# Householder steps: the reflector's scalar ahead of its size, one tile's copy ahead, one column of p on GpSimd

## The edit

ScalarE copies the part of v_raw that lies in the tile without the leading element as soon as the column is there, and after `nb` makes only the other tile's part. GpSimd makes the second tile's element of p while both tiles take part; ScalarE makes one. VectorE's operations are the same ones in another order: `nb` is made ahead of `h`, the first product with the lead column ahead of `half_abs`, `rh` after `inb`; in the last 126 steps `vc` comes after the gain and `vp` after the next column.

```diff
@@ -546,7 +548,14 @@
                 pool.wait_ge(y_ready_, n)
                 nc.gpsimd.tensor_tensor(y_low[odd][:, ts], yc[odd][:, 0, ts], below[:, ts, lead],
                                         ALU.mult).then_inc(low_y_ready, 1)
+                if c0 < P:
+                    pool.wait_ge(nb_ready, n)
+                    pool.wait_ge(c_ready, n)
+                    nc.gpsimd.tensor_scalar(p_col[odd][:, 1:2], yc[odd][:, 1, 1:2], NB[:, j:j + 1], yc[odd][:, 0, 1:2],
+                                            ALU.mult, ALU.add).then_inc(p1_ready, 1)
                 pool.wait_ge(v_ready, n)
+                if c0 < P:
+                    pool.wait_ge(other_ready, n)
                 pool.wait_ge(rh_ready, n)
                 nc.gpsimd.tensor_scalar(v_half[odd][:, ts], v_raw[odd][:, ts], sc[odd][:, 7:8], 0.5, ALU.mult,
                                         ALU.mult).then_inc(vh_ready, 1)
@@ -607,8 +616,12 @@
             nc.scalar.activation(rsum_bc[:], banks[3][:, 0:N], ACT.Copy).then_inc(rsum_saved, 1)
             for j in range(STEPS):
                 k, c0, i = panel(j)
-                lead, t0, n, odd = j + 1, c0 // P, j + 1, j % 2
+                lead, t0, tl, n, odd = j + 1, c0 // P, (j + 1) // P, j + 1, j % 2
                 nb, rh = NB[:, j:j + 1], sc[odd][:, 7:8]
+                if t0 == 0:
+                    act.wait_ge(a_ready, n)
+                    nc.scalar.activation(v_raw[odd][:, 1 - tl:2 - tl], AE[:, 1 - tl, here_a(j):here_a(j) + 1],
+                                         ACT.Copy).then_inc(other_ready, 1)
                 act.wait_ge(floor_ready, n)
                 nc.scalar.activation(sc[odd][:, 0:1], sc[odd][:, 1:2], ACT.Sqrt).then_inc(root_ready, 1)
                 if i == 0 and k > 0:
@@ -616,18 +629,16 @@
                     act.wait_ge(ET_ready, k)
                     nc.scalar.activation(ET, banks[7][0:PK, :], ACT.Copy).then_inc(ET_saved, 1)
                 act.wait_ge(nb_ready, n)
-                for t in range(t0, T):
-                    ins = nc.scalar.activation(v_raw[odd][:, t:t + 1], I_[:, t, lead:lead + 1], ACT.Identity,
-                                               bias=AE[:, t, here_a(j):here_a(j) + 1], scale=nb)
-                ins.then_inc(v_ready, 1)
+                nc.scalar.activation(v_raw[odd][:, tl:tl + 1], I_[:, tl, lead:lead + 1], ACT.Identity,
+                                     bias=AE[:, tl, here_a(j):here_a(j) + 1], scale=nb).then_inc(v_ready, 1)
                 act.wait_ge(c_ready, n)
-                for t in range(t0, T):
-                    ins = nc.scalar.activation(p_col[odd][:, t:t + 1], yc[odd][:, 1, t:t + 1], ACT.Identity,
-                                               bias=yc[odd][:, 0, t:t + 1], scale=nb)
-                ins.then_inc(p_ready, 1)
+                nc.scalar.activation(p_col[odd][:, t0:t0 + 1], yc[odd][:, 1, t0:t0 + 1], ACT.Identity,
+                                     bias=yc[odd][:, 0, t0:t0 + 1], scale=nb).then_inc(p_ready, 1)
 
                 act.wait_ge(rh_ready, n)
                 act.wait_ge(v_ready, n)
+                if t0 == 0:
+                    act.wait_ge(other_ready, n)
                 act.wait_ge(ay_ready, n)
                 act.wait_ge(low_a_ready, n)
                 if i == 0 and k > 0:
@@ -1224,24 +1235,25 @@
                 at_sign = hh.n
                 dve.wait_ge(root_ready, n)
                 hh.post(V.reciprocal(inv_root, root))
-                got = hh.n
+                at_inv = hh.n
+                between(0)
                 hh.wait(at_sign)
                 hh.post(V.tensor_tensor(half_abs, alpha, sign, ALU.mult))
-                between(0)
-                hh.wait(got)
+                at_half = hh.n
+                hh.wait(at_inv)
                 dve.wait_ge(floor_ready, n)
                 hh.post(V.scalar_tensor_tensor(out=twice, in0=inv_root, scalar=floor, in1=root, op0=ALU.mult,
                                                op1=ALU.add))
-                got = hh.n
+                at_twice = hh.n
                 between(1)
-                hh.wait(got)
+                hh.wait(at_twice)
+                V.tensor_tensor(nb, twice, sign, ALU.mult).then_inc(nb_ready, 1)
+                hh.wait(at_half)
                 hh.post(V.scalar_tensor_tensor(out=h, in0=twice, scalar=half_abs, in1=floor, op0=ALU.mult, op1=ALU.add))
-                got = hh.n
-                V.tensor_tensor(nb, twice, sign, ALU.mult).then_inc(nb_ready, 1)
-                hh.wait(got)
-                V.reciprocal(rh, h).then_inc(rh_ready, 1)
+                at_h = hh.n
                 dve.wait_ge(nb_ready, n)
                 hh.post(V.reciprocal(inb, nb))
+                return at_h, hh.n
 
             def product_with_panel_start(j, t0, c0):
 
@@ -1289,7 +1301,7 @@
                 sigma = banks[4 + odd][:, 2 * i + 1:2 * i + 2]
                 V.tensor_scalar(sc[odd][:, 1:2], sigma, 1e-36, None, ALU.max).then_inc(floor_ready, 1)
                 if i == 0:
-                    reflector(j, lambda place: None)
+                    at_h, at_inb = reflector(j, lambda place: None)
                     if k > 0:
                         add_update(k - 1)
                     product_with_panel_start(j, t0, c0)
@@ -1311,8 +1323,7 @@
                         if t == T - 1:
                             ins.then_inc(c_ready, 1)
 
-                    reflector(j, lead_column)
-                at_inb = hh.n
+                    at_h, at_inb = reflector(j, lead_column)
                 low_a = a_low[odd][:, ts]
 
                 def first_product():
@@ -1342,29 +1353,35 @@
                     dve.wait_ge(low_a_ready, n)
                     hh.post(V.tensor_scalar(a_gain[:, ts], low_a, rh, inb, ALU.mult, ALU.mult))
 
-                first_product()
-                at_vy = hh.n
-                hh.wait(at_inb)
-                low_part()
+                def size_inverse():
+
+                    hh.wait(at_h)
+                    V.reciprocal(rh, H_row[:, j:j + 1]).then_inc(rh_ready, 1)
+
                 if t0 == 0:
+                    size_inverse()
+                    hh.wait(at_inb)
+                    low_part()
+                    first_product()
                     scaled_column()
                     hh.wait(hh.n)
                     next_column(a_gain[:, ts], vy)
                     lead_terms()
-                    hh.wait(hh.n)
-                    hh(V.tensor_scalar(vp, vc, nb, vy, ALU.mult, ALU.add))
                 else:
-                    lead_terms()
-                    at_vc = hh.n
+                    first_product()
+                    size_inverse()
+                    hh.wait(at_inb)
+                    low_part()
                     scaled_column()
                     at_gain = hh.n
-                    hh.wait(at_vc)
-                    hh.post(V.tensor_scalar(vp, vc, nb, vy, ALU.mult, ALU.add))
-                    at_vp = hh.n
+                    lead_terms()
                     hh.wait(at_gain)
                     next_column(a_gain[:, ts], vy)
-                    hh.wait(at_vp)
+                hh.wait(hh.n)
+                hh(V.tensor_scalar(vp, vc, nb, vy, ALU.mult, ALU.add))
                 dve.wait_ge(p_ready, n)
+                if t0 == 0:
+                    dve.wait_ge(p1_ready, n)
                 dve.wait_ge(vh_ready, n)
                 V.scalar_tensor_tensor(out=AE[:, ts, N + 2 * i + 1], in0=v_half[odd][:, ts], scalar=vp,
                                        in1=p_col[odd][:, ts], op0=ALU.mult, op1=ALU.subtract).then_inc(w_ready, 1)
```

More of the change, by code:

```diff
@@ L343, in spectral_lstm_kernel @@
         partner_ready = sem("partner_ready")
+        other_ready = sem("other_ready")
+        p1_ready = sem("p1_ready")
         x1_shift_ready = sem("x1_shift_ready")
```

## What the kernel has to compute

```python
    deg = jnp.sum(A, axis=0) + jnp.sum(A, axis=1) - jnp.diagonal(A)
    d_inv_sqrt = jnp.where(deg > 0, jax.lax.rsqrt(deg), 0.0)
    L_norm = d_inv_sqrt[:, None] * (jnp.diag(deg) - A) * d_inv_sqrt[None, :]
    _, U = jnp.linalg.eigh(L_norm)
    agg = jnp.einsum('mn,bnd->bmd', U.T, x)
    out = jax.nn.relu(agg @ W1 + b1) @ W2 + b2
    x = _layernorm(x + jnp.einsum('nm,bmd->bnd', U, out))
    ...
    x = _layernorm(x + L1_gnn(x, adj, ...))
```

## Where the time went without the edit

| | |
|---|---|
| time, median of 3 runs | 1940.67 us (1937.69 to 1940.95) |
| profiled execution, its own time | 1936.61 us |
| its span in the profile | 1934.9 us |
| busy: VectorE / TensorE / ScalarE / GpSimd | 78% / 70% / 39% / 11% |
| chain that ended last: VectorE / TensorE | 54% / 38% |

### One profiled run, no edit

The page is one execution under the profiler, slowest core; times in us unless marked ns, Lnnn a source line. Parts: engine busy times, 40 slices in busy tenths (PEclk is TensorE's granted clock), DMA queues, the critical chain, the costliest instruction groups (busy, mean ns, idle before and its releaser), DMA issues.

```text
span 1934.9 us, 25687 instructions
## 1 busy us (share of the span) xinstructions
PE 1358.2 (70%) x5346; PEld 1064.4 (55%) x5346; DVE 1500.8 (78%) x9238; ACT 751.7 (39%) x2159; POOL 211.6 (11%) x871
## 2 busy tenths in 40 slices
PE   4887888888887666666665233312588999999996
PEld 3666666666666656666664022201456567575745
DVE  5887887887887888878788999999956556565646
ACT  2333333333333333333333133332504556566565
POOL 2111111111111111111113000000040000000000
PEclk7555555555555555555555556655989999999998
DMA  5000000000000000000000000000000000000000
GB/s 146 1 1 1 1 1 1 1 1 1 1 1 1 1 1 1 1 1 1 1 1 1 1 1 1 1 0 1 0 0 0 1 1 22 0 22 0 9 13 22
DMA packets 13358, 12.64 MB, mean 7 GB/s; under 512 B 768, under 2 KB 10144, under 8 KB 13216
## 3 DMA queue, kind: packets, MB, share of 16 engines
q1 hardware_dynamic: 13216, 11.23, 2.1%
HBM read 7.03 MB, written 4.19 MB: 6 GB/s over the span
## 4 chain that ended last, share of the span: by engine, by line
DVE 54%; PE 38%; issue 5%; ACT 3%; POOL 0%; DVEq 0%; ACTq 0%; POOLq 0%
PE bank L1102 14%; PE bank L893 8%; DVE rowD L1465 4%; PE bank L852 3%; DVE wk L1307 3%; PE bank L1112 3%; DVE AE L1336 3%; DVE z_low L1331 3%; DVE a_gain L1343 3%; DVE sc L1326 3%; DVE q L1479 2%; DVE xst L1264 2%; DVE H_row L1238 2%; DVE sc L1290 2%; DVE sc L1355 2%
## 5 line engine op out<-in xcount | busy, mean ns | idle before, releaser
L852 PE MATMUL bank<-ident,AE 128*128 128x128 f32 x383 | 148.4, 457 | 211.4 <-DVE AE L1336 202.4
L620 ACT ACTIVATE v_raw<-I_tile,AE,NB 128x1 f32<-128x1 f32 x382 | 133.7, 381 | 243.0 <-DVE NB L1240 243.0
L903 PE MATMUL bank<-AE,yc 128*128 128x2 f32 x764 | 203.8, 360 | 29.5 <-DVE yc L1264 13.4
L903 PEld LDWEIGHTS bank<-AE,yc 128*128 128x128 f32 x764 | 182.0, 319 | 64.1 <-DVE yc L1264 44.0
L893 PEld LDWEIGHTS bank<-AE 128*128 128x128 f32 x764 | 182.5, 319 | 59.8 <-DVE AE L1369 59.8
L613 ACT ACTIVATE sc<-sc 128x1 f32<-128x1 f32 x254 | 51.5, 203 | 404.1 <-DVE sc L1290 404.1
L893 PE MATMUL bank<-AE 128*128 128x2 f32 (+31 forms) x764 | 198.6, 382 | 9.8 <-DVE AE L1369 1.9
L852 PEld LDWEIGHTS bank<-ident,AE 128*128 128x128 f32 x383 | 60.2, 198 | 232.9 <-DVE AE L1336 223.9
L986 PE MATMUL bank<-dx,pair_bf 128*128 128x448 bf16 (+1 forms) x54 | 26.1, 483 | 219.9 <-DVE dx L1431 219.9
L1250 DVE CUSTOM_DVE_ANT_0 xst<-AE,bank 128x256 f32<-128x256 f32 (+7 forms) x382 | 114.7, 325 | 55.9 <-PE bank L852 52.9
L897 PE MATMUL bank<-AE,I_tile 128*128 128x2 f32 (+30 forms) x492 | 149.7, 396 | 0.0
(11 more groups left out here) (491 smaller groups left out, 3249.1 us busy)
## 6 DMA issues: line engine op xcount, KB each, us to landing
out_dram<-xs SPq DMA_DIRECT2D x16, 256.0 KB, 2.4
adj_sb<-in_adj_dram SPq DMA_DIRECT2D x1, 256.0 KB, 2.9
b_bc<-in_L_gnn_b_dram SPq DMA_DIRECT2D x2, 64.0 KB, 4.1
W1s<-in_L_gnn_W_dram SPq DMA_DIRECT2D x1, 64.0 KB, 2.5
W2s<-in_L_gnn_W_dram SPq DMA_DIRECT2D x1, 64.0 KB, 2.5
Wg0s<-in_L_gnn_Wg_dram SPq DMA_DIRECT2D x1, 64.0 KB, 2.2
Wg1s<-in_L_gnn_Wg_dram SPq DMA_DIRECT2D x1, 64.0 KB, 2.2
bg_bc<-in_L_gnn_bg_dram SPq DMA_DIRECT2D x1, 64.0 KB, 4.8
```

Of the source, the lines that this page charges most:

```text
L620: ins = nc.scalar.activation(v_raw[odd][:, t:t + 1], I_[:, t, lead:lead + 1], ACT.Identity, bias=AE[:, t, here_a(j):here_a(j) + 1], scale=nb)
L852: ins = nc.tensor.transpose(banks[j % 2][:, t * P:(t + 1) * P], AE[:, t, here_a(j):here_a(j) + 1].to_broadcast([P, P]), ident[:])
L903: ins = nc.tensor.matmul(banks[odd][:, N:N + 2], yc[odd][:, 0, t:t + 1].to_broadcast([P, P]), AE[:, t, place:place + 2], start=(t == t0), ...
```

## Forecast, written ahead of the run

Each step was taken as a closed loop from VectorE's w through TensorE's product to the next step, with VectorE's order deciding. Terms -8.7 + 9.8 = +1.1 us gave 1941 us, range 1930 to 1950.

## Timing with the edit

The edit hardly moved the run time (-0.37%).

The changed kernel takes 1932.18 us (median of 6; 1931.26 to 1933.85), the kernel before in runs beside it 1939.99 us: ratio 0.9963, 95% interval 0.9951 to 0.9975. It is 0.4% faster.

The account below looks back on a forecast made before the run.

Parts of the forecast that it names:

- the first half's term: First half, 124 ordinary steps: VectorE's new order brings w 0.07 us sooner a step, 8.7 us saved.
- stall of the half-sized alpha: First half, VectorE: half-sized alpha waits for the sign; a product put between removes about 0.05 us of stall.
- nb's earlier place: First half, VectorE: making nb before the size, with the later order, gives some 0.02 us more.
- the second half's loss: Second half, 122 ordinary steps: vp and w each wait for their predecessor, w about 0.08 us later, 9.8 us lost.
- The doubt that part of the loss might hide behind TensorE's transpose: Second half: if the transpose, not w, holds the weight load, up to 8.7 us of saving remain, 1932 us.
- the moves on ScalarE and GpSimd are beside the loop: Tridiagonalization steps: moving a tile of p to GpSimd and the other tile's copy ahead frees time beside the loop only.

## Review

### Why the prediction was wrong: the wait for TensorE in the first half

The forecast was about no change (1941 us: 8.7 us saved in the first half of the steps, 9.8 us lost in the second; on the 1940.67 us of the time before, this sum gives 1941.8 us). Measured were 1932.18 us against 1939.99 us, ratio 0.9963 (0.9951 to 0.9975): a small gain, where about no change, 1.1 us of loss, was forecast.

**The main cause of the outcome.** In the first half of the Householder steps, VectorE's vy, a scalar on the way to the next column, waits for TensorE's product with y. In the kernel before it started 0.04 us after that product in all 120 ordinary steps (those that are neither first nor last of a panel), whatever VectorE did ahead of it. The change makes nb early enough that z_low, a masked y that is scaled with nb's reciprocal and needs no other scalar of the step, can run ahead of this wait instead of behind it; so the gain (`a_gain`), the next operation of the chain, starts 0.13 us sooner in steps 1 to 18 of a panel, and the first half takes 564.9 us instead of 579.1 us. With z_low alone put back behind vy, it took 578.6 us, and the kernel 1945.15 us. With z_low alone put ahead in the kernel before, where nb is late, the kernel took 1943.84 us against 1938.08 us: the earlier nb and the new place are both needed. The second half gives 8.7 us back, because the next column, which used to run between vp (the last scalar that w needs) and w, now stands ahead of vp, and w comes later; with the old order there alone it took 418.9 us instead of 435.2 us, and the kernel 1914.31 us.

**The step that failed: the first half's term.** It was put at 124 x 0.07 = 8.7 us, from a stall of the half-sized alpha (0.05 us) and nb's earlier place (0.02 us), as if VectorE's queue set the time up to the gain; z_low's move ahead of vy got no term at all. The first half gained 14.2 us, and not by those stalls: with all scalars in the new order and only z_low behind vy, hardly anything was saved (578.6 us against 579.1 us, 4.389 us a step against 4.409 us). That 0.07 us lies near the 0.08 us by which the step that was read, late in its panel, got shorter is luck: with z_low behind vy, steps 27 to 30 were not shorter either. They gain less than the 0.13 us of most steps because there the products with the pairs are wide (54 columns and more), and in the changed kernel VectorE reaches vy only some 0.10 us after TensorE's product is ready. The trace of before could have shown the wait: vy's start lay 0.17 us behind that of the reciprocal ahead of it in an early step, where the two reciprocals lay 0.08 us apart, and 0.04 us behind the product's end. A smaller misreading of the same rows changed nothing: at the end of a step of the first half vc does not wait for the next column but starts 0.14 us behind its start.

**Near by luck: the second half's loss.** Forecast were 0.08 us a step and 9.8 us in all, for the new order at the step's end; measured 0.075 us and 8.7 us. But two terms lie in this number. The new order at the step's end costs 0.139 us a step (3.397 us, against 3.258 us with the old order put back), 16.3 us in all. The scalars' new order saves 0.064 us a step there (3.258 us against 3.322 us before), 7.6 us in all, because in the second half vy starts 0.41 us after TensorE's product and so does not wait for it. The prediction credited the scalars' saving to the first half, where the wait for TensorE swallows it, named none for the second, where it counts, and put the cost of the order 0.06 us too low; the two errors cancel. The doubt that part of the loss might hide behind TensorE's transpose of the next column was not borne out: with that column 0.23 us sooner, the weight load waited 0.26 us for w. The one place where the earlier column helped is the change of panels, where the next step needs no w: these steps fell from 3.27 to 3.04 us, 0.7 us for three.

**Right: the moves on ScalarE and GpSimd are beside the loop.** Added alone to the kernel before they took 1938.07 us against 1938.08 us. In the changed kernel ScalarE's busy time fell from 751.7 to 707.2 us and GpSimd has 128 operations more; in every ordinary step their last input for w was there 0.10 us or more before vp, the scalar that w waits for, had even started. No run took the moves out of the changed kernel.

**What a wait shows and what it costs.** The Trainium skill, "Perfetto Trace Analysis", Per-engine timelines, says that a profiled VectorE instruction begins with its execution and that waiting in the queue is outside the window. The trace agrees: vy's wait shows in no duration, and only 0.02 us of it as idle time. The Trainium skill, "VectorE: DVE Perf Modes", The DRAIN you can't avoid and Rules for kernel authors, found that semaphores cost nothing extra in a chain of eight copies and advises to keep down the count of operations, not of semaphores. For these small operations that is not the whole count: with the same operations and as many waits, the old order at the step's end took 3.258 us a step and the new one 3.397 us, since an operation that waits for a result starts 0.03 to 0.04 us after the end of the one that makes it and others start 0.12 to 0.19 us after the start of the one ahead, so that it matters what fills the gap. The Trainium skill, "VectorE: DVE Perf Modes", The DRAIN you can't avoid, also says that a next operation that is not held starts earlier, before the one ahead has drained, and these distances agree.

### What to carry to other kernels

In a chain of small operations on one engine, find the one that waits for another engine, by its start against that engine's end and not by idle time, and put ahead of it all that does not need its result; make early what that work depends on, or the move costs (1943.84 us against 1938.08 us here). Behind the wait, start the chain that ends in what the next engine needs first, and fill its gaps with the rest: in the second half here that order alone made 16.3 us of difference (418.9 us against 435.2 us). An operation made earlier pays only where no other engine is waited for behind it: the same scalars saved 7.6 us in the second half and next to nothing in the first. Read steps at both ends of a loop whose widths grow before one step is multiplied by all.

### What the runs showed of the hardware

- A wait of VectorE for TensorE ended 0.04 us after the product's end in the records, in 120 of 120 ordinary steps of the first half before.
- At the end of a step, small VectorE operations that wait for nothing overlap: a start follows the last one's by 0.12 to 0.20 us, while each lasts 0.21 to 0.28 us; an operation that waits for a result starts 0.03 to 0.04 us after the end of the one that makes it, which is 0.31 us start to start from vp to w, with or without another operation between them.
- An added GpSimd operation of 0.34 us in every step of the first half, beside VectorE's, and with it the moves on ScalarE, left that half as long as it was (579.7 us against 579.1 us).
